# Two attention layers on one core: own bands of a tile copied on chip by ScalarE, the other bands through DRAM scratch

## The diff under test

For chunk i, the band i already lies on the partitions 32i to 32i+31 that it is wanted on. ScalarE now copies these four bands (32 partitions by 512 each) from `mix` to `bands` (`copy_own`), and counts them in a semaphore of their own. The stores and loads of `spread` leave them out: `others(i)` gives one piece for the first and last chunk and two pieces for the middle ones, so a tile has six stores and six loads in place of four and four, of 0.75 MB each way in place of 1 MB. VectorE's transposes, and the reload of `mix` with adjacency rows, wait for the copies as well.

```diff
@@ -36,6 +36,7 @@
 SLOTS = 2
 RING = 4
 LAG = GROUP + 1
+BAND_LOADS = 2 * BANDS - 2
 DMA = 16
 EPS = 1e-5
 Q_SCALE = D ** -0.5
@@ -150,6 +151,7 @@
         x_loaded = [sem(f"x_loaded{i}") for i in range(CHUNKS)]
         adj_loaded = [sem(f"adj_loaded{i}") for i in range(SLOTS)]
         bounced = [sem(f"bounced{i}") for i in range(CHUNKS)]
+        own_copied = sem("own_copied")
         banded = [sem(f"banded{i}") for i in range(SLOTS)]
         row_loaded = [sem(f"row_loaded{i}") for i in range(2)]
         last_loaded = [sem(f"last_loaded{i}") for i in range(2)]
@@ -185,6 +187,10 @@
         def band(of, i):
             return of[i * BAND:(i + 1) * BAND]
 
+        def others(i):
+
+            return [at for at in (slice(0, i), slice(i + 1, BANDS)) if at.start < at.stop]
+
         @block.sync
         def _(sp):
             def load_qk(layer, w):
@@ -209,12 +215,16 @@
                     sp.wait_ge(tile_turned, (n - SLOTS + 1) * GROUP)
                 for i in range(CHUNKS):
                     sp.wait_ge(combined, n * CHUNKS + i + 1)
-                    sp.dma_start(scratch[n % SLOTS, i], mix[:, n % SLOTS, i * BANK:(i + 1) * BANK])\
-                        .then_inc(bounced[i], DMA)
+                    for at in others(i):
+                        rows_at = slice(at.start * BAND, at.stop * BAND)
+                        sp.dma_start(scratch[n % SLOTS, i, rows_at], mix[rows_at, n % SLOTS, i * BANK:(i + 1) * BANK])\
+                            .then_inc(bounced[i], DMA)
                 for i in range(CHUNKS):
-                    sp.wait_ge(bounced[i], DMA * (n + 1))
-                    sp.dma_start(band(bands, i)[:, n % SLOTS], scratch[n % SLOTS, i].rearrange("(b c) n -> c b n", b=BANDS))\
-                        .then_inc(banded[n % SLOTS], DMA)
+                    sp.wait_ge(bounced[i], len(others(i)) * DMA * (n + 1))
+                    for at in others(i):
+                        sp.dma_start(band(bands, i)[:, n % SLOTS, at],
+                                     scratch[n % SLOTS, i].rearrange("(b c) n -> c b n", b=BANDS)[:, at])\
+                            .then_inc(banded[n % SLOTS], DMA)
 
             def load_rows(g, pair):
                 to = rows_of(g)[:, 2 * pair:2 * pair + 2]
@@ -250,6 +260,7 @@
             for n in range(ALL):
                 spread(n)
                 if n + SLOTS < ALL:
+                    sp.wait_ge(own_copied, (n + 1) * BANDS)
                     load_adj(n + SLOTS)
                 if n == TILES:
                     sp.wait_ge(bv_made, 1)
@@ -259,6 +270,7 @@
                     replace_rows(0)
                 if n == TILES + 3 * GROUP + 3:
                     replace_rows(1)
+                    sp.wait_ge(own_copied, (ALL - 1) * BANDS)
                     for pair in range(2):
                         load_rows(GROUPS - 1, pair)
             for pair in range(2):
@@ -412,9 +424,19 @@
                 nc.scalar.activation(probs_by_tile, scores, ACT.Exp, bias=exp_bias[:, n % 2:n % 2 + 1], scale=1.0,
                                      accum_out=row_sum[:, n % 2:n % 2 + 1]).then_inc(exped, 1)
 
+            def copy_own(n):
+
+                if n >= SLOTS:
+                    act.wait_ge(tile_turned, (n - SLOTS + 1) * GROUP)
+                for i in range(BANDS):
+                    act.wait_ge(combined, n * CHUNKS + i + 1)
+                    nc.scalar.activation(band(bands, i)[:, n % SLOTS, i], band(mix, i)[:, n % SLOTS, i * BANK:(i + 1) * BANK],
+                                         ACT.Copy).then_inc(own_copied, 1)
+
             def quarter(layer, t):
 
-                act.wait_ge(combined, (layer * TILES + min(t, TILES - 1)) * CHUNKS)
+                if t < TILES:
+                    copy_own(layer * TILES + t - 1)
                 for k in range(QUARTER):
                     keep_hi(layer * GROUPS * BLOCKS + (t - LAG) * QUARTER + k)
 
@@ -442,14 +464,18 @@
             softmax(0)
             keep_r(1, first_pair)
             keep_v(0, 1, second_pair)
+            copy_own(0)
             split_wv(1)
             softmax(1)
             keep_r(2, first_pair)
             keep_v(0, 2, second_pair)
+            copy_own(1)
             softmax(2)
+            copy_own(2)
             keep_q(1, first_pair)
             turn_to_nat(1)
             softmax(3)
+            copy_own(3)
             keep_fold(1)
             keep_row_const(1)
             softmax(4)
@@ -474,6 +500,7 @@
             quarter(0, TILES - 1)
             split_x1(0)
             softmax(TILES - 1)
+            copy_own(TILES - 1)
             quarter(0, TILES)
             split_x1(1)
             keep_q(GROUPS, first_pair)
@@ -489,12 +516,16 @@
             softmax(TILES)
             keep_v(1, 2, first_pair)
             keep_v(1, 3, second_pair)
+            copy_own(TILES)
             softmax(TILES + 1)
             keep_v(1, 4, first_pair)
             keep_v(1, 5, second_pair)
+            copy_own(TILES + 1)
             softmax(TILES + 2)
+            copy_own(TILES + 2)
             keep_q(GROUPS + 1, first_pair)
             softmax(TILES + 3)
+            copy_own(TILES + 3)
             keep_v(1, 6, second_pair)
             softmax(TILES + 4)
             keep_v(1, 7, first_pair)
@@ -503,6 +534,7 @@
                     keep_q(GROUPS + t // GROUP + 1, first_pair)
                 quarter(1, t)
                 softmax(TILES + t)
+            copy_own(ALL - 1)
             for jj in range(BLOCKS * GROUPS + (TILES - LAG) * QUARTER, LAYERS * GROUPS * BLOCKS):
                 keep_hi(jj)
             g = GROUPS - 1
@@ -614,7 +646,8 @@
 
             def turn_tile(n):
                 gg, k = n // GROUP, n % GROUP
-                dve.wait_ge(banded[n % SLOTS], DMA * BANDS * (n // SLOTS + 1))
+                dve.wait_ge(own_copied, (n + 1) * BANDS)
+                dve.wait_ge(banded[n % SLOTS], DMA * BAND_LOADS * (n // SLOTS + 1))
                 if n == 0:
                     dve.wait_ge(x_lo, 6)
                     dve.wait_ge(x_lo_pool, 2)
```

## The computation

```python
def _layer(x, cooccur, wq, bq, wk, bk, wv, bv, scale):      # x 2048x256, cooccur 2048x2048, all f32
    q = x @ wq.T + bq
    k = x @ wk.T + bk
    v = x @ wv.T + bv
    att = softmax(einsum('ac,bc->ab', q, k) * scale, axis=-1)
    att = att + cooccur
    return relu(att @ v)

def _L0_gnn_ref(x, cooccur, ...):                           # scale = 1 / sqrt(256)
    x = _layer(x, cooccur, wq0, bq0, wk0, bk0, wv0, bv0, scale) + (x @ wres.T + bres)
    x = _layer(x, cooccur, wq1, bq1, wk1, bk1, wv1, bv1, scale) + x
    return x

out = _layernorm(x + _L0_gnn_ref(x, adj, ...), axis=-1)
```

## The kernel as it stood

| | before |
|---|---|
| median of 3 runs | 509.02 us (506.8 to 514.3) |
| profiled execution | 505.56 us, span 503.8 us |
| TensorE matmul busy | 458.9 us (91%) |
| VectorE busy | 349.9 us (69%) |
| ScalarE busy | 180.2 us (36%) |
| GpSimd busy | 158.8 us (32%) |
| mean granted TensorE clock | 0.95 of full speed |
| DMA moved | 109.27 MB, 217 GB/s over the span |
| chain that ended last | PE 50%, DMA 23%, DVE 17%, issue 4%, SPq 3%, ACT 1% |
| of it by line | scratch store 13%, scratch load 7% |

### One profiled run, no edit

One profiled execution on the slowest core, in us unless ns is written; L12 is line 12 of the kernel. 1 busy time (PEld: TensorE's weight loads), 2 busy tenths in 40 slices (PEclk: granted clock), 3 DMA queues, 4 the chain that ended last, 5 costly groups with the idle time before them and its releaser, 6 DMA issues.

```text
span 503.8 us, 5890 instructions
## 1 busy us (share of the span) xinstructions
PE 458.9 (91%) x2028; PEld 372.8 (74%) x2028; DVE 349.9 (69%) x630; ACT 180.2 (36%) x278; POOL 158.8 (32%) x139
## 2 busy tenths in 40 slices
PE   6899989989999999986999989799989998797891
PEld 6788877878888888855887777688778887575681
DVE  3557887756688677786337796567788867687644
ACT  5443325335244333534413422334333433241430
POOL 2000002504343545455400000344435443455451
PEclk8899989999999999997999988899999999978797
DMA  8909999999999999995005999999999997999312
GB/s 276 210 33 269 272 249 261 253 253 244 225 268 266 261 266 246 265 269 110 0 1 157 245 262 259 262 256 261 254 268 261 259 257 210 266 264 246 105 28 56
DMA packets 51774, 109.27 MB, mean 217 GB/s; under 512 B 7836, under 2 KB 13856, under 8 KB 47648
## 3 DMA queue, kind: packets, MB, share of 16 engines
q1 hardware_dynamic: 50528, 108.29, 82.7%
q10 hardware_dynamic: 1152, 0.60, 0.5%
q0 software_dynamic: 64, 0.00, 0.0%
HBM read 73.21 MB, written 35.65 MB: 216 GB/s over the span
## 4 chain that ended last, share of the span: by engine, by line
PE 50%; DMA 23%; DVE 17%; issue 4%; SPq 3%; ACT 1%; POOLq 0%; DVEq 0%; POOL 0%
PE psum L906 20%; PE psum L926 19%; DMA band_scratch<-mix 13%; DMA bands<-band_scratch 7%; DVE mix L612 5%; PE psum L886 5%; DVE turned L632 4%; DVE chunk_max L590 3%; PE psum L859 2%; PE psum L876 2%; DMA turned<-x_columns 2%; PE psum L890 2%; DMA out<-y 1%; SPq L204 1%; ACT probs L412 1%
## 5 line engine op out<-in xcount | busy, mean ns | idle before, releaser
L287 POOL TENSOR_TENSOR ring<-turned,ring 128x512 fp32r<-128x512 f32 x112 | 146.2, 1333 | 315.0 <-ACT ring L406 315.0
L926 PE MATMUL psum<-ring,v_hl 128*128 128x512 f32 x768 | 186.2, 400 | 13.0 <-ACT ring L406 12.8
L906 PE MATMUL psum<-x_hl,q_hl 128*128 128x512 f32 x768 | 187.5, 401 | 9.8 <-ACT probs L412 9.8
L926 PEld LDWEIGHTS psum<-ring,v_hl 128*128 128x128 f32 x768 | 147.3, 194 | 47.5 <-issue 13.9
L906 PEld LDWEIGHTS psum<-x_hl,q_hl 128*128 128x128 f32 x768 | 148.1, 194 | 42.5 <-issue 11.4
L412 ACT ACTIVATE probs<-psum,exp_bias 128x2048 f32<-128x2048 f32 x32 | 63.1, 1970 | 140.6 <-DVE exp_bias L600 140.6
L406 ACT ACTIVATE ring<-turned 128x512 fp32r<-128x512 f32 x128 | 72.5, 623 | 101.1 <-DVE mix L612 42.1
L632 DVE STREAM_TRANSPOSE turned<-bands 128x512 f32<-128x512 f32 x128 | 79.6, 679 | 31.9 <-DMA bands<-band_scratch 31.8
L612 DVE SCALAR_TENSOR_TENSOR mix<-probs,inv_sum,mix 128x512 f32<-128x512 f32 x128 | 93.9, 796 | 2.0 <-DMA mix<-adj 0.9
L590 DVE TENSOR_REDUCE chunk_max<-psum 128x1 f32<-128x512 f32 x128 | 81.7, 678 | 16.0 <-PE psum L906 15.9
L605 DVE RECIPROCAL inv_sum<-row_sum 128x1 f32<-128x1 f32 x32 | 5.0, 155 | 44.0 <-ACT probs L412 44.0
(11 more groups left out here) (66 smaller groups left out, 162.8 us busy)
## 6 DMA issues: line engine op xcount, KB each, us to landing
mix<-adj SPq DMA_DIRECT2D x128, 256.0 KB, 6.8
band_scratch<-mix SPq DMA_DIRECT2D x128, 256.0 KB, 7.1
bands<-band_scratch SPq DMA_DIRECT2D x128, 256.0 KB, 4.2
turned<-x_columns SPq DMA_DIRECT2D x4, 512.0 KB, 7.5
y<-x_rows SPq DMA_DIRECT2D x24, 64.0 KB, 2.0
out<-y SPq DMA_DIRECT2D x24, 64.0 KB, 3.6
mix<-x_rows SPq DMA_DIRECT2D x8, 64.0 KB, 1.9
turned<-wq0T SPq DMA_DIRECT2D x1, 256.0 KB, 3.1
```

Source lines behind the costliest of these rows:

```text
L287: pool.tensor_tensor(ring_block(jj, 1), turned_block(jj), ring_block(jj, 0).bitcast(F32), ALU.subtract).then_inc(pool_lo, 1)
L906: ins = nc.tensor.matmul(psum[:, c, :], q_hl[:, gg % 2, a, jc, t * P:(t + 1) * P], x_hl[:, b, jc, c * BANK:(c + 1) * BANK], start=(i == 0 ...
L926: ins = nc.tensor.matmul(z_ps[:, cc, :], v_hl[:, a, j, cc * P:(cc + 1) * P], ring[:, jj % RING, b], start=(j == 0 and b == 0 and a == 0), ...
```

## A guess before measuring

TensorE was taken to bound the first layer, the round trip the second, with TensorE close behind. Second-layer tile and gap savings, less 2 to 4 us for issues and copies, made about 8 us net: 501 us, range 489 to 513.

## On the chip

New time over old: 0.9686, so faster.

The changed kernel takes 494.35 us (median of four runs, 493.2 to 495.81) where the kernel before takes 510.36 us beside it: a ratio of 0.9686, 95% interval 0.9606 to 0.9766, so about 3.1% or 16 us faster. The profiled span went from 503.8 to 492.1 us.

A forecast was written before the change was run, and what follows sets the result against it.

The forecast's parts named there:

- 12 to 13 us won and 2 to 4 us lost: Second layer: about 1 us on some ten tiles, 2 to 3 us at wide gaps; against them 2 to 4 us for issues and copies.
- The store should land about 1 us earlier, the load some 0.5 us: Round trip of each tile: 0.5 MB less, 1.9 us of DMA time, lands the store about 1 us and the load 0.5 us earlier.
- Four further DMA issues at 0.57 us each: Four added DMA issues a tile at 0.57 us each: loads are issued about 1.1 us longer, eating much of the load's gain.
- About 1 us on each of some ten tiles, 2 to 3 us at the wide gaps: Second layer: about 1 us saved on each of some ten tiles, 2 to 3 us at wide gaps and with the better clock behind them.
- In the first layer fewer bytes buy nothing: First layer: TensorE busy 60.00 of 60 us at full clock, DMA engines at 0.98, so fewer bytes gain nothing.
- Copies ahead of the query evictions: perhaps 2 us: Near the layer starts: ScalarE's copies stand ahead of the query evictions and cost perhaps 2 us.
- The way to slower: SyncE's four extra issues, 2.3 us, postpone adjacency loads and next store; second layer 1 us a tile longer, some 522 us; over 2% slower 0.10.

## Afterwards

### Why the prediction was right, and which terms were mis-sized

The forecast was 501 us, from 489 to 513, with the second layer's round trip relieved and small costs beside it. The time is 494.35 us: the way and the place were right, the gain of 16 us is twice the 8 us that were forecast. The likeliest outcome by the stated chances was a change within 2% (0.54); the measured 3.1% had been given 0.36. The forecast's own terms, 12 to 13 us won and 2 to 4 us lost, make 8 to 11 us, and it took the low end.

**The main cause is the 0.5 MB a tile that no longer crosses queues that were full.** With all bytes put back, in the same six pieces and with the four copies still made, the kernel took 515.13 us, 1.3% more than before. With the bytes left out and the copies taken away it took 490.7 us. And the kernel before, with 0.5 MB a tile taken from the adjacency prefetch and not from the round trip, took 485.2 us (ratio 0.953), much as the kernel without copies did when it left out 0.5 MB of the round trip in as few transfers, 484.57 us (0.955). So the gain does not need the round trip's own bytes to go: bytes of another transfer on the same queue, in like number, did as much.

**"The store should land about 1 us earlier, the load some 0.5 us": this step was mis-sized.** The median store landed 2.9 us earlier (7.1 to 4.2 us) and the load 1.3 us (4.2 to 2.9). The estimate charged the store a share of the bytes saved. But the store waits for all that stands ahead of it in the queue. One turn of SyncE in the kernel before shows it: the last load of the previous tile's round trip, issued at 350.19 us, the last adjacency rows, at 352.06 us, and the last store, at 354.23 us, with KB and us to landing:

```profile
bands<-band_scratch SPq DMA_DIRECT2D x1, 256.0 KB, 5.4
```

```profile
mix<-adj SPq DMA_DIRECT2D x1, 256.0 KB, 7.6
```

```profile
band_scratch<-mix SPq DMA_DIRECT2D x1, 256.0 KB, 8.0
```

So when the last store was issued, the queue still had a load to finish until 355.6 us and the four adjacency loads until 359.7 us; the four stores themselves landed from 360.25 to 362.21 us. Of the last store's 8.0 us, 5.4 us pass before the last adjacency rows have landed. When the adjacency was halved, SyncE was early, the store came to a nearly empty queue, and an unchanged store landed in 2.2 us. So fewer bytes help twice: SyncE gets through its turn sooner, and the next store comes to a shorter queue. The Trainium skill, "DMA: Bandwidth & Descriptors", section "Queues, rings and completion order", states that each DMA engine takes the descriptors of a ring in order, though a later one may finish its write first. The trace agrees as far as it goes: the twelve transfers of this turn, four of each kind, landed in the order in which they were issued, from 351.42 to 362.21 us.

**"Four further DMA issues at 0.57 us each" was misread.** The 0.57 us came from four loads in 2.27 us, but in that batch SyncE waits for each chunk's store to land, and the single issues took 0.30 to 0.33 us (ns, least, median and most):

```profile
L216 SPq DMA_DIRECT2D bands<-band_scratch x4: 303/316/331, 360.3 to 362.2; - x4
```

In the changed kernel six loads took 2.66 us, 0.39 us more than these four, where 1.1 us had been reckoned.

**The gross values were larger, and so were the costs.** At six transfers each way the bytes are worth 5.6% of the time before (ratio 1.0203 with them, 0.9644 without, neither with copies), some 28 us, where 12 to 13 us had been reckoned. Against them stand the four further transfers a tile: 10 us while all bytes are moved (518.85 us), and still about 5 us when they are not (0.9644 against 0.955). The prediction had 2 to 4 us for these and the copies together. By the medians, 10 us for the pieces, less 28 for the bytes, plus 4 for the copies make the gain; they must, since each is the difference of two runs on the way from the kernel before to the changed one. So two errors of opposite sign stand behind the forecast: the bytes were worth more than twice what was reckoned, and pieces and copies cost some 14 us in place of 2 to 4. That the time still fell inside the range is in part luck.

**"About 1 us on each of some ten tiles, 2 to 3 us at the wide gaps" had the distribution wrong.** In the second layer eight ordinary steps from tile to tile gave 2.5 us together, and three long ones 10.1 us (a step runs from the start of one tile's exponential to that of the next): 16.85, 14.09 and 16.93 us became 11.69, 11.54 and 14.52. An ordinary step was near TensorE's limit already (47.73 of 50 us busy, now 49.81), as the prediction said; the long steps lie where the round trips of the layer begin and where SyncE also stores and replaces output rows. Gaps cost twice: after an idle time of 4.54 us the next 24 matmuls ran at a granted clock of 0.71, a mix of the chip's 1.2 and 2.4 GHz, in 7.86 us, and after the 1.83 us that are left of it at 0.77, in 7.35 us; at full clock 24 of them took 5.60 us. The length of the gap does not set the clock alone: earlier in the changed kernel the clock was 0.64 after 2.82 us, and the 24 matmuls took 8.62 us. The rows of these three stretches of matmuls, before, after, and the earlier one after:

```profile
441.58:449.44 7.86, 7.86 (x25) 6.31 (x26) 6.60 (x12) 2.19 (x4) 5.61 (x6) 0.71 1.04 228
```

```profile
432.40:439.75 7.35, 7.35 (x25) 5.87 (x26) 6.19 (x11) 4.70 (x8) 4.42 (x5) 0.77 0.93 246
```

```profile
300.93:309.55 8.62, 8.62 (x26) 6.85 (x26) 5.52 (x10) 3.26 (x6) 0.00 (x0) 0.64 0.91 264
```

(Columns: stretch, length, busy us of TensorE's matmuls, its weight loads, VectorE, ScalarE and GpSimd with counts, granted TensorE clock, DMA share, GB/s.)

**"In the first layer fewer bytes buy nothing" held for the sum, not for its terms.** TensorE was busy 60.00 of 60 us there in both kernels, and the first layer's last exponential came at 213.32 us, 1.6 us later than the 211.76 us before. With four transfers each way fewer bytes moved it little: 211.25 us with four pieces of three bands and no copies, 212.09 us with half of the adjacency. But with six transfers and all bytes it came at 219.50 us without copies and 217.77 us with them, against 210.29 and 213.32 us with the own bands' bytes left out. So in this layer the bytes paid back 4.5 to 9.2 us of what the pieces cost, which the prediction did not have.

**"Copies ahead of the query evictions: perhaps 2 us" was near.** At the start of each layer, from the third tile's exponential to the fourth's, the changed kernel loses 1.5 us (12.24 for 10.70 us, and 10.97 for 9.43 us), and with the copies taken away these steps are as before: some 3 us in all. The loss of 2.8 us early in the second layer is this 1.5 us and 1.3 us that the next 24 matmuls took longer (8.62 us at a granted clock of 0.64, for 7.33 us at 0.77). What the copies cost by the whole time is less sharp: 494.35 against 490.7 us, with overlapping intervals; with all bytes moved they cost nothing that shows (515.13 us with them, 518.85 without).

**The way to slower was real, but not the larger part.** The prediction feared that four further issues a tile postpone the transfers behind them, for some 522 us. The pieces alone, with all bytes and no copies, took 518.85 us; the bytes outweighed them. That SyncE's issues were the way is not shown, since what a further transfer costs the DMA engines was not measured apart. The queue's packets kept the engines busy for less time with the pieces, 404 us for 417 us, which is a hint for SyncE and no more.

### What to carry to other kernels

When the DMA share of a stretch is at 1.0 and one queue carries both a prefetch and a round trip on the critical chain, read the time to landing as a backlog. Bytes taken from either shortened the round trip here by more than their own transfer time: 0.5 MB, about 2 us at the 259 GB/s of that stretch, and the store landed 2.9 us sooner in one case and 4.9 us in the other. Count transfers as well as bytes: here two further pieces each way in a tile gave back 5 of some 23 us (ratio 0.955 against 0.9644), so a cut that keeps the number of transfers is worth looking for (in the kernel tested it left out a band that is needed). And look for the gain at the long steps, not at the mean tile: the ordinary tile was already at TensorE's limit.

### What the runs showed of the hardware

- A 256 KB store from 128 partitions landed in 2.2 us with the queue nearly empty and in 7.1 us behind 1 MB of loads (medians over the kernel); a 256 KB load into 32 partitions took 4.2 and 4.3 us in the same two kernels. The load is issued when the stores ahead of it have landed, and goes with its own bytes (3.4 us at 192 KB in four pieces); the store goes with what stands ahead of it.
- In the turn shown above, with the DMA engines at 1.01, adjacency loads of 256 KB landed 1.1 to 1.2 us apart and stores of 256 KB 0.6 to 0.7 us apart: a store held the queue about half as long as a load of the same size.
- Cutting 2 of 4 transfers in two, each way, with the same bytes, cost 10 us over 32 tiles, 0.3 us a tile, though each single piece was smaller; six stores then took SyncE 3.5 to 3.7 us, about 0.6 us each, and six loads 2.8 to 3.5 us; in the changed kernel, with fewer bytes, six loads took 2.66 us, 0.44 us each, and six stores 3.1 to 3.4 us.
- ScalarE's copy of 32 partitions by 512 took as long as an activation of 128 by 512, 628 and 622 ns. The groups of the page of the kernel after (busy, mean ns of one, idle before):

```profile
L433 ACT ACTIVATE bands<-mix 32x512 f32<-32x512 f32 x128 | 80.4, 628 | 26.7 <-DVE mix L644 24.4
...
L418 ACT ACTIVATE ring<-turned 128x512 fp32r<-128x512 f32 x128 | 72.3, 622 | 27.8 <-PE psum L959 18.9
```
